# Reordering small work around a TensorE stream: z of one batch on VectorE, a hit sum one slot later, register loads moved

**Profiler page.** How to read it: one execution, slowest core, us unless ns; L and a number is a source line. 1 busy time by engine, 2 the same in 40 slices (tenths; PEclk the granted TensorE clock), 3 DMA queues, 4 the chain that set the end, 5 groups by cost and what they waited for, 6 DMA issues and landing times.

```text
span 111.3 us, 2540 instructions
## 1 busy us (share of the span) xinstructions
PE 104.8 (94%) x834; PEld 101.7 (91%) x834; DVE 85.3 (77%) x276; ACT 61.2 (55%) x155; POOL 71.0 (64%) x141
## 2 busy tenths in 40 slices
PE   6999599798999999999999999999999999999990
PEld 6778499787999989999999999999999999999990
DVE  6677989899899969989649989962998877283241
ACT  4159998999797779922499054135425060154100
POOL 4036888769999799868899837663091550645700
PEclk9999999999999999999999999999999999999999
DMA  1699995000000074000005502002900037420002
GB/s 43 159 338 358 306 381 185 3 0 0 0 3 6 3 174 203 0 9 0 0 3 171 215 0 94 0 3 77 297 12 3 0 103 197 180 94 0 0 6 94
DMA packets 8159, 10.35 MB, mean 93 GB/s; under 512 B 1936, under 2 KB 6544, under 8 KB 8144
## 3 DMA queue, kind: packets, MB, share of 16 engines
q1 hardware_dynamic: 7776, 10.13, 28.5%
q10 hardware_dynamic: 368, 0.04, 0.3%
HBM read 9.09 MB, written 1.08 MB: 91 GB/s over the span
## 4 chain that ended last, share of the span: by engine, by line
PE 79%; POOL 12%; DVE 4%; issue 3%; POOLq 0%; DVEq 0%
PE ps_h L1411 23%; PE ps_u L1411 22%; PE ps_y L1439 20%; PE ps_a L1439 3%; PE ps_c L1358 3%; PE ps_u L1284 2%; POOL up_lo L353 2%; PE ps_b L1341 1%; PE ps_a L1329 1%; PE ps_h L1293 1%; PE ps_c L1300 1%; POOL rs L373 1%; DVE st L872 1%; POOL not_over L422 1%; POOL dev L407 1%
## 5 line engine op out<-in xcount | busy, mean ns | idle before, releaser
L454 POOL TENSOR_TENSOR gc<-prod,weights 128x512 f32<-128x512 f32 x16 | 26.8, 1686 | 18.0 <-DMA weights<-gates 9.0
L701 ACT ACTIVATE sil<-ps_h 128x512 f32<-128x512 f32 (+1 forms) x20 | 10.7, 546 | 14.3 <-PE ps_h L1411 14.3
L1439 PE MATMUL ps_y<-dn_hi,g_hi 128*128 128x256 f32 x63 | 18.0, 286 | 0.0
L1439 PE MATMUL ps_y<-dn_hi,g_lo 128*128 128x256 f32 x63 | 17.7, 281 | 0.0
L1439 PE MATMUL ps_y<-dn_lo,g_hi 128*128 128x256 f32 x63 | 17.7, 281 | 0.0
L712 ACT ACTIVATE g_hi<-gc 128x512 fp32r<-128x512 f32 x16 | 9.7, 629 | 12.4 <-POOL gc L454 12.4
L1140 DVE TENSOR_TENSOR g_lo<-gc,g_hi 128x512 fp32r<-128x512 f32 x16 | 13.0, 831 | 3.6 <-ACT g_hi L712 3.5
L1411 PE MATMUL ps_h<-z_hi,up_hi 128*128 128x256 f32 x70 | 14.6, 290 | 0.0
L1411 PE MATMUL ps_h<-z_lo,up_hi 128*128 128x256 f32 x70 | 14.1, 283 | 0.0
L1411 PE MATMUL ps_u<-z_hi,up_hi 128*128 128x256 f32 x70 | 14.0, 282 | 0.0
L1284 PE MATMUL ps_u<-ones 128*128 128x128 f32 x90 | 13.1, 297 | 1.0 <-POOL ones L459 1.0
(11 more groups left out here) (210 smaller groups left out, 252.1 us busy)
## 6 DMA issues: line engine op xcount, KB each, us to landing
weights<-gates SPq DMA_DIRECT2D x8, 512.0 KB, 4.5
x_sb<-in_x SPq DMA_DIRECT2D x4, 256.0 KB, 6.1
up_raw<-in_w1t SPq DMA_DIRECT2D x4, 256.0 KB, 5.8
up_raw<-in_w3t SPq DMA_DIRECT2D x4, 256.0 KB, 6.0
dn_raw<-in_w2t SPq DMA_DIRECT2D x4, 256.0 KB, 6.3
out_x<-fin SPq DMA_DIRECT2D x3, 256.0 KB, 2.1
out_x<-fin SPq DMA_DIRECT2D x2, 128.0 KB, 1.7
ctx_sb<-in_ctxT SPq DMA_DIRECT2D x1, 192.0 KB, 3.8
```

What stands on the lines that cost most here:

```text
L454: nc.gpsimd.tensor_tensor(gc[k % 2][:, :].rearrange("p (n t q) -> p n t q", n=2, t=T), prod[s][:, :].rearrange("p (n t q) -> p n t q", n=2 ...
L701: nc.scalar.activation(sil[i % 2][:, :w], ps_h[i % 2][:, :w], ACT.Silu).then_inc(silu_ready, 1)
L1439: last = nc.tensor.matmul(dst[:, t * D:(t + 1) * D], g[s][:, tok], w[:, e, :], start=(s == 0 and first and m == 0), stop=(s == SLOTS - 1 a ...
```

**Starting point.**

- Time, median of 3: 113.33 us
- The profiled execution: 113.09 us, span 111.3 us
- TensorE (PE) busy: 104.8 us, 94%
- VectorE (DVE) busy: 85.3 us, 77%
- GpSimd (POOL) busy: 71.0 us, 64%
- ScalarE (ACT) busy: 61.2 us, 55%
- Shares of the chain that ended last: PE 79%, POOL 12%, DVE 4%, issue 3%

**Reference program.**

```python
def xattn(h, adj_raw, Wq, Wk, gamma_raw):            # h: (4, 256, 64)
    sim = einsum('bhnd,bhmd->bnm', Q, K) / (sqrt(d) * H)
    threshold = top_k(sim, 76)[0][:, :, -1:]
    A = sigmoid(sim) * (sim >= threshold)
    A = (A + swapaxes(A, -1, -2)) * 0.5
    return (1 - gamma) * adj_raw + gamma * A

def ffn(x, ...):
    scores = softmax(xf @ gate_w.T)
    weights, idx = top_k(scores, 2)
    g = silu(einsum('td,eid->eti', xf, w1)) * einsum('td,eid->eti', xf, w3)
    y = einsum('etd,te->td', einsum('eti,edi->etd', g, w2), comb)
    return y + silu(xf @ ws1.T) * (xf @ ws3.T) @ ws2.T

x = x + xattn(ctx, layernorm(x), ...)
x = x + ffn(layernorm(x), ...)
```

**Modification.** VectorE computes z of batch 1 as it did that of batch 0, so GpSimd's `norm2(1)` stops after the power, and ScalarE's `normed2(1)` is gone; `residual1(1)` moves one product earlier. `sum_hits(1)` moves behind `up(0, 1)`. The register loads of the hit sums leave `select` and stand behind other work, and `read_hits(3)` stands ahead of the last search for the largest. GpSimd computes `norm2(2)` ahead of `norm1(3)`.

```diff
@@ -435,7 +435,7 @@
             def norm2(b):
                 pool.wait_ge(stats2_ready, b + 1)
                 link(nc.gpsimd.tensor_scalar(var2[:, :], mv2[:, :, 1], 1e-5, None, ALU.add))
-                if b == 0:
+                if b <= 1:
                     nc.gpsimd.tensor_tensor(rs2[:, :], var2[:, :], minus_half[:, :], ALU.pow).then_inc(rs2_ready, 1)
                 else:
                     link(nc.gpsimd.tensor_tensor(rs2[:, :], var2[:, :], minus_half[:, :], ALU.pow))
@@ -521,8 +521,8 @@
             gate(0, 2)
             add_masked(2)
             lower_down(2)
+            norm2(2)
             norm1(3)
-            norm2(2)
             gate(0, 3)
             gate(0, 4)
             lower_down(3)
@@ -766,7 +766,6 @@
             second_balance(2)
             tanh_logits(0)
             silu(0, 3)
-            normed2(1)
             last_pivot(2)
             silu(0, 4)
             high_z(1)
@@ -967,11 +966,15 @@
                         near_mark[t] = done[0]
                 if b == 0 and r == 1:
                     load_hits(b)
+                if b == 3 and r == 1:
+                    read_hits(b)
                 for t in range(T):
                     dve.wait_ge(dve_self, near_mark[t])
                     nc.vector.max(near[:, t, 8 * r:8 * r + 8], left[:, t, :]).then_inc(dve_self, 1)
                     done[0] += 1
                     near_mark[t] = done[0]
+                if b == 3 and r == 1:
+                    load_hits(b)
 
             def pick_kth(t):
                 return nc.vector.scalar_tensor_tensor(kth_pick[:, t, :], above[:, t, :], count[:, t:t + 1],
@@ -996,8 +999,6 @@
                     dve.wait_ge(dve_self, near_mark[t])
                     last = pick_kth(t)
                 last.then_inc(kth_ready, 1)
-                if b >= 1:
-                    load_hits(b)
                 dve.wait_ge(kth_ready, b + 1)
                 dve.wait_ge(sig_ready, b + 1)
                 for t in range(T):
@@ -1056,12 +1057,12 @@
                 dve.wait_ge(x1_ready, b + 1)
                 stats(x1[b % 3], st2, mv2, stats2_ready)
 
-            def norm2_first():
-
-                dve.wait_ge(rs2_ready, 1)
-                dve.wait_ge(stats2_ready, 1)
-                for t in range(T):
-                    nc.vector.tensor_scalar(z[:, t, :], x1[0][:, t, :], mv2[:, t, 0:1], rs2[:, t:t + 1],
+            def normed2(b):
+
+                dve.wait_ge(rs2_ready, b + 1)
+                dve.wait_ge(stats2_ready, b + 1)
+                for t in range(T):
+                    nc.vector.tensor_scalar(z[:, t, :], x1[b % 3][:, t, :], mv2[:, t, 0:1], rs2[:, t:t + 1],
                                             ALU.subtract, ALU.mult).then_inc(z_ready, 1)
 
             def low_z(b):
@@ -1188,7 +1189,7 @@
             add_masked0()
             residual1(0)
             score_stats(2)
-            norm2_first()
+            normed2(0)
             lower_up(1, 0)
             count_above(1)
             low_z(0)
@@ -1198,14 +1199,16 @@
             take_near(1, 1)
             lower_up(3, 0)
             gate_values(0, 0)
+            read_hits(1)
             lower_up(3, 1)
-            read_hits(1)
+            load_hits(1)
             select(1)
             norm1(2)
             gate_values(0, 1)
+            residual1(1)
             gate_values(0, 2)
-            residual1(1)
             route_a(0)
+            normed2(1)
             route_b(0)
             low_g(0, 0)
             score_stats(3)
@@ -1219,6 +1222,7 @@
             take_near(2, 1)
             read_hits(2)
             norm1(3)
+            load_hits(2)
             select(2)
             gate_values(1, 1)
             gate_values(1, 2)
@@ -1237,7 +1241,6 @@
             low_g(0, 3)
             low_g(0, 4)
             take_near(3, 1)
-            read_hits(3)
             select(3)
             gate_values(2, 0)
             gate_values(2, 1)
@@ -1476,8 +1479,8 @@
             transpose_z(0)
             keep_warm(2)
             up(0, 0)
+            up(0, 1)
             sum_hits(1)
-            up(0, 1)
             up(0, 2)
             transpose_masked(1)
             logits(0)
```

**Predicted.** TensorE was taken as the bound, its matmuls back to back from batch 0's second slot on. Gains of 0.15 and 0.1 us, about 0.25 in sum, gave 113.33 - 0.25 = 113.1 us, range 112.6 to 113.5.

**After the run.** New time over old: 1.0092, so slower.

The kernel became slower: 113.92 us, the median of 6 runs (113.85 to 114.78), against 113.03 us before (6 runs, 112.65 to 113.62). The ratio is 1.0092, with a 95% interval of 1.0050 to 1.0133.

The account below looks back on a forecast made before the run.

Parts of the forecast that it names:

- Scaling first: GpSimd, ahead of batch 3's first norm: moves some 2.5 us of work away, so z(2) stops setting the pace; wins 0.1 us.
- VectorE's z of batch 1: VectorE computing z of batch 1: shortens a lane that TensorE does not wait for, by 0.4 us.
- the 0.5 us in front of the hit sum: TensorE, batch 1's hit sum before batch 0's second slot: most returns as a third-slot wait, 0.15 us stays won.
- The register loads: Hidden loads for the hit sums: shorten lanes that TensorE does not wait for, by 0.4 us each.
- The way to the other side: VectorE's z between routing parts: gates 1.2 us later, TensorE waits for batch 2's z or down products; about 114.2 us.

**Why the prediction was wrong.**

The prediction was 113.1 us, 0.25 us faster; measured were 113.92 us against 113.03, a ratio of 1.0092 (1.0050 to 1.0133). The main cause is the new order on GpSimd, with batch 2's second norm ahead of batch 3's first. Made alone in the kernel before, it took the ratio to 1.0057 (1.0023 to 1.0092). Put back alone in the changed kernel, it brought the ratio down to 1.0018 (0.9990 to 1.0046). The rest is z of batch 1 on VectorE, which alone took the ratio to 1.0032 (1.0004 to 1.0061).

Times below, where no kernel's own are named, are counted from the first matmul of slot 0 of batch 0 (at 23.60 us in the profile before and at 23.39 after). The stretch is the time from there to the end of the last down product: 85.12 us before, 86.05 after, each in one profiled execution.

- **Scaling first was to take some 2.5 us of GpSimd's work out of the way of batch 2's z, and to win 0.1 us.** This is the step that failed. What it counted did come: z of batch 2 started at 30.53 instead of 31.67, and TensorE's four transposes of it took 0.60 us in the timeline instead of 0.69. But it left out what batch 3's first norm had been filling, and what stands behind both norms on GpSimd. Batch 2's statistics are only there at 28.08, so GpSimd sat idle for 0.69 us that batch 3's norm had filled, and the gating of batch 0's slot 3 began at 32.66 instead of 31.59. The gating holds the buffer of the next batch's product, which began at 34.39 instead of 33.33, and TensorE waited 0.55 us for it. A second buffer for that product took this wait away, yet the ratio stayed at 1.0063 (1.0033 to 1.0093), because batch 3's hit marks, behind the gating on the same engine, then held TensorE.
- **VectorE's z of batch 1 was to shorten a lane that TensorE does not wait for.** This failed too. On VectorE, z pushed the score statistics of batch 3 back by 0.98 us, and GpSimd waited 0.95 us for them. Although GpSimd saved two instructions of batch 1's norm, its next two gatings ended at 23.62 instead of 23.34, and VectorE's choice of the 76th score for batch 2, which was held until then, ended later with them. With order and z both put back the ratio was 1.0011 (0.9982 to 1.0041), and the stretch 85.08 us, for 85.12 before the change.
- **The two add up at one place.** Gating of slot 3 starts at 31.59 us before. It is 0.66 us later with the order alone, 0.25 later with z alone and 1.07 later with the whole change. Before, VectorE had ended the next product 0.50 us ahead of TensorE's first matmul that needs its bank (57.62 and 58.12 in that profile), and a first delay uses this up. The order alone lengthens the stretch by 0.47 us, z alone (by the later transposes) by 0.27, the whole change by 0.93. The timed runs add up as well: 1.0057 and 1.0032 for 1.0092.
- **Of the 0.5 us in front of the hit sum, most was to come back as a wait for the first slot's product, and 0.15 to stay.** The mechanism was right, and the term too large. The wait in front of the third slot was 0.57 us, and the slot started 0.13 us earlier than before (5.21 for 5.34). The second slot started 0.89 us earlier and not 0.5 (1.53 for 2.42), as the sum's own time left its front with the wait, and nothing came of that, since the third slot waited. The third slot's first matmul behind the wait took 0.47 us for 0.40, and that slot ended at 8.29 for 8.35: 0.06 us stayed.
- **The register loads** were to bring TensorE nothing, and brought nothing. In batch 1 the mask began at 6.36 for 6.59, and TensorE's transposes of it waited in neither kernel. With the loads in their new places and order and z put back, the masks of batches 2 and 3 began at 23.55 for 23.58 and at 41.55 for 41.42: those lanes were no shorter.
- **The way to the other side was: z between the routing parts delays batch 0's gates, GpSimd's gating and all behind it slides, TensorE waits for batch 2's z, about 114.2 us.** That this came near the measured time was luck, as the larger part of the loss came from the order. Its entry was another, too. The gates did leave later (the last routing instruction started at 14.31 for 13.33), yet the gating showed no wait for their transfer; it was the score statistics that came late. From there on z alone went the way that was described: GpSimd's gating ended later, and TensorE's transposes of batch 2's z took 0.69 us in the chain, where they took 0.53.

**What to carry to other kernels.**

When two pieces of one engine's queue change places, ask which inputs of the first are there at that moment, and what behind the pair releases a buffer or a mark: the piece that was moved back may have been filling a wait. An instruction put on an engine with idle time still delays everything behind it there, so follow those outputs to the engine that waits for them. An engine at 63% busy can set the end of one at 94%, by waits of half a microsecond.

**What the runs showed of the hardware.**

VectorE and GpSimd hold each other up. VectorE's pick of the 76th score reads two small tiles of 16 values per row. It took 0.23 us when it started as GpSimd's gating ended, and 0.97 us when it started at 46.31 and the gating ran to 47.24. In the kernel before it took 0.70 us and ended at 46.98, behind a gating that ended at 46.94:

```profile
43.65 3.29 POOL L454 TENSOR_TENSOR gc<-prod,weights 128x512 f32<-128x512 f32 x2
46.28 0.70 DVE L977 SCALAR_TENSOR_TENSOR kth_pick<-above,count,near 128x16 f32<-128x16 f32 x1
```

In the other direction, in the kernel after, GpSimd's addition and power on two values per row took 0.57 and 1.01 us while VectorE wrote the low parts of two gated products (51.37 to 52.63), and 0.22 and 0.71 us right after, for the next norm:

```profile
53.90 0.22 POOL L372 TENSOR_SCALAR var<-mv 128x2 f32<-128x2 f32 x1
54.20 0.71 POOL L373 TENSOR_TENSOR rs<-var,minus_half 128x2 f32<-128x2 f32 x1
```

The Trainium skill, in "SBUF — State Buffer", section "SBUF: two separate sides", says that a VectorE instruction with two inputs in SBUF and a GpSimd instruction that reads SBUF lock each other out of a shared pair of ports: the one that starts first has it for its whole length, and the other is blocked. The ends of the pick in these traces, 47.28 behind 47.24 and 46.98 behind 46.94, agree with it. So the size of the small instruction does not bound what it costs: what the other engine has under way does.
